# Value products of two key blocks in one batch, and maximum items placed unevenly around the batches

**Profiler page.** How to read it: one execution, slowest core, us unless ns; L and a number is a source line. 1 busy time by engine, 2 the same in 40 slices (tenths; PEclk the granted TensorE clock), 3 DMA queues, 4 the chain that set the end, 5 groups by cost and what they waited for, 6 DMA issues and landing times. The chain is left out here.

```text
span 1116.1 us, 19897 instructions
## 1 busy us (share of the span) xinstructions
PE 1018.1 (91%) x6818; PEld 438.6 (39%) x6818; DVE 833.5 (75%) x1593; ACT 679.4 (61%) x1325; POOL 219.9 (20%) x463
## 2 busy tenths in 40 slices
PE   6598999999999999999999999999999962999990
PEld 2253434343434334343434344333433231565650
DVE  5679888888888888888888888888884848222325
ACT  6312777777777777777677776777777743333332
POOL 7100111111111111111111111111111100455540
PEclk9776999999999999999999999999999985899995
DMA  8461020202111020202011020202110015111103
GB/s 220 50 199 45 1 54 1 54 3 53 25 30 41 15 54 2 55 2 53 15 41 38 17 55 1 54 2 53 31 39 11 4 62 205 34 39 41 39 31 115
DMA packets 23241, 52.57 MB, mean 47 GB/s; under 512 B 8460, under 2 KB 10892, under 8 KB 22248
## 3 DMA queue, kind: packets, MB, share of 16 engines
q1 hardware_dynamic: 18056, 42.35, 14.0%
q0 software_dynamic: 3936, 7.62, 2.5%
q10 hardware_dynamic: 1152, 1.35, 0.4%
HBM read 35.30 MB, written 12.98 MB: 43 GB/s over the span
## 5 line engine op out<-in xcount | busy, mean ns | idle before, releaser
L499 ACT ACTIVATE probs<-s_ps 128x512 f32<-128x512 f32 x1088 | 571.1, 604 | 249.7 <-PE s_ps L338 144.0
L428 DVE TENSOR_REDUCE red<-mx_ps 128x1 f32<-128x512 f32 x1024 | 634.7, 683 | 110.2 <-PE mx_ps L270 85.4
L365 PE MATMUL pv_ps<-probs,v_head 128*32 128x512 f32 x2048 | 272.8, 605 | 0.2 <-POOL probs L523 0.2
L267 PE MATMUL mx_ps<-k_up,q_up 111*128 111x512 bf16 (+3 forms) x640 | 225.9, 360 | 16.5 <-DMA q_up<-split 15.1
L338 PE MATMUL s_ps<-q_up,k_up 114*128 114x512 bf16 (+3 forms) x640 | 219.3, 349 | 1.3 <-ACT probs L499 1.3
L264 PE MATMUL mx_ps<-k_low,q_low 96*128 96x512 bf16 (+2 forms) x576 | 201.3, 351 | 3.2 <-DVE red L428 2.5
L341 PE MATMUL s_ps<-q_low,k_low 99*128 99x512 bf16 (+3 forms) x576 | 198.0, 346 | 4.1 <-ACT probs L499 2.0
L523 POOL TENSOR_SCALAR_AFFINE_SELECT probs<-probs 128x128 f32<-128x128 f32 x256 | 75.7, 296 | 613.3 <-ACT probs L499 612.1
L264 PEld LDWEIGHTS mx_ps<-k_low,q_low 96*128 96x128 bf16 x576 | 56.3, 98 | 146.9 <-DVE red L428 112.6
L267 PEld LDWEIGHTS mx_ps<-k_up,q_up 111*128 111x128 bf16 x640 | 63.1, 99 | 92.6 <-DVE red L428 48.8
L1439 DVE TENSOR_TENSOR hid<-sg,s_ps 128x512 f32<-128x512 f32 x39 | 26.8, 688 | 84.7 <-PE s_ps L1247 84.7
(11 more groups left out here) (219 smaller groups left out, 730.7 us busy)
## 6 DMA issues: line engine op xcount, KB each, us to landing
o_scratch<-o_head SPq DMA_DIRECT2D x13, 256.0 KB, 3.2
wg<-gate_cols SPq DMA_DIRECT2D x1, 2048.0 KB, 8.1
wu<-up_cols SPq DMA_DIRECT2D x1, 2048.0 KB, 12.5
wd<-down_cols SPq DMA_DIRECT2D x1, 2048.0 KB, 9.3
back<-y_rows SPq DMA_DIRECT2D x4, 512.0 KB, 5.4
q_scratch<-split SPq DMA_DIRECT2D x1, 1536.0 KB, 6.7
r_scratch<-split SPq DMA_DIRECT2D x1, 1536.0 KB, 9.9
k_scratch<-split SPq DMA_DIRECT2D x1, 1536.0 KB, 13.6
```

Of the source, the lines that this page charges most:

```text
L267: last = nc.tensor.matmul(bank[:, left:BANK], q_up[s][0:UP_MAX_ROWS, t * P:(t + 1) * P], k_up[s][0:UP_MAX_ROWS, k0 + left:k0 + BANK], star ...
L365: last = nc.tensor.matmul(bank[32 * c:32 * c + 32, :], v_head[s][:, kb, :], src, start=(kb == 0), stop=True, skip_group_check=True)
L428: nc.vector.reduce_max(red[:, s, j // NC, j % NC:j % NC + 1], bank, AX.X).then_inc(mx_read, 1)
L499: nc.scalar.activation(probs[:, n % PER_GROUP], score_bank(hd, n)[:], ACT.Exp, scale=SCALE).then_inc(s_read, 1)
```

**Starting point.**

- median of three runs: 1118.02 us (1117.55 to 1119.4)
- the profiled execution's own time: 1117.88 us
- its span: 1116.1 us
- TensorE busy: 1018.1 us (91%)
- VectorE busy: 833.5 us (75%)
- ScalarE busy: 679.4 us (61%)
- value products, L365: 272.8 us busy in 2048 records
- exponentials, L499: 571.1 us busy, 604 ns each
- item reductions, L428: 634.7 us busy, 683 ns each

**Task.**

```python
Q, K, V = x @ Wq, x @ Wk, x @ Wv                 # 16 heads, 8 columns each
term1 = einsum('bhqd,bhkd->bhqk', Q, K)
term2 = einsum('bhqd,kd->bhqk', Q, r)            # r: sinusoids by distance
scores = (term1 + u.K + rel_shift(term2 + v.r)) / sqrt(8)
attn = softmax(scores, axis=-1)                  # 2048 x 2048 for each head
out = einsum('bhqk,bhkd->bqhd', attn, V)
x = layernorm(x + out @ Wo + bo)
x = layernorm(x + experts(x))                    # top 2 of 8
```

**Patch.** Value products of two key blocks are issued together, eight tiles a batch or nine at the end of a group, six score tiles after the last of them. The special place of a head's first block is gone. The last nine tiles of a head are multiplied in the next head, after its sixth score tile. The items of the maximum follow a list of 17 counts, one for each score tile of a group: two before some tiles, none before others. The last head keeps its own list of places for its items.

```diff
-LAG = 4
-FIRST_LAG = 2
+LAG = 6
+VALUE_KEYS = 2
...
+ITEMS_AHEAD = (1, 1, 2, 1, 1, 1, 0, 1, 1, 2, 1, 0, 2, 1, 1, 0, 1)
+DUE = list(itertools.accumulate(ITEMS_AHEAD * NC))
+DUE = [d + (n >= TILES // NC - 1) for n, d in enumerate(DUE)]
...
             def pe_last_values(pe, hd):
-                for m in range(TILES - NC - 1, TILES):
+                for m in range(TILES - VALUE_KEYS * NC - 1, TILES):
                     pe_values(pe, hd, m)
...
                     while at < len(items) and (n >= last_head_at(items[at]) if hd.h == NH - 1 else
-                                               at * TILES < (n + 1) * (PAIRS + 1)):
+                                               at < DUE[n]):
...
-                    if n >= LAG + FIRST_LAG and n - LAG - FIRST_LAG == NC - 1:
-                        for m in range(NC):
-                            pe_values(pe, hd, m)
                     for g in range(TPC):
-                        for r in range(TPC):
+                        for r in range(0, TPC, VALUE_KEYS):
                             first = g * PER_GROUP + r * NC
-                            end = first + NC + (1 if r == TPC - 1 else 0)
-                            if n == end - 1 + LAG and first > 0:
+                            end = first + VALUE_KEYS * NC + (1 if r + VALUE_KEYS == TPC else 0)
+                            if n == end - 1 + LAG:
                                 for m in range(first, end):
                                     pe_values(pe, hd, m)
```

More of the change, by code:

```diff
@@ L4 @@
 from contextlib import ExitStack
+import itertools
 import numpy as np
```

**Forecast.** TensorE, busy 99.75 of 100 us, was taken to bound the head loop. Saving 1.7 us a head over 15 heads, 25 us, less 0.9 for the last batch and 1 for head-change stalls, it predicted 1094 us, 1087 to 1104.

**After the run.** Change in run time: -1.5%.

The changed kernel takes 1101.65 us (median of four runs, 1099.62 to 1102.0), the kernel before 1117.94 on the same chip. The ratio is 0.9848, 95% interval 0.9831 to 0.9865: a gain of 16.3 us. The forecast was 1094 us, 1087 to 1104. The profiled execution took 1102.0 us, its span is 1100.2 against 1116.1.

The account below looks back on a forecast made before the run.

Parts of the forecast that it names:

- The price of a turn: Head loop, TensorE: entry into a value batch 0.09 us plus exit 0.12, about 0.21; eight fewer turns save 1.7 a head.
- TensorE does not find the slots full: Head loop, eight-tile batches: two or three items wait in VectorE's four slots; VectorE idles some tenths, its work staying below TensorE's.
- the other side: Head loop: starved VectorE cannot catch up; TensorE waits 0.25 us in each of 120 batches, giving 1123 us; chance slower 0.06.
- the last was given little: Last head: little gain counted, because it has other limits.
- The forecast's terms: Whole kernel: 25 us saved over 15 heads, 0.9 us given back in the last batch, 1 us off for head-change stalls.
- The 0.9 us that the four more tiles of the last batch were to cost: Last head, after the last score: its last batch grows by four tiles, giving 0.9 us back.

**Why the prediction was right in direction and too high in size.**

**The main cause.** The change gains because it halves TensorE's turns between the bfloat16 products of scores and maxima and the float32 value products, from 16 to 8 a head. With the turns alone put back, and the pairs of key blocks, the lag of six score tiles and the places of the items kept, a steady head (one of the thirteen between the first and the last two) went from 49.19 to 51.11 us and the kernel from 1101.65 to 1130.86. The prediction named this cause.

**The price of a turn** was forecast at 0.21 us, 1.7 us a head. It is 0.23: the entry is 0.09 as forecast, but the exit costs 0.14 and not 0.12, for the second four tiles of a batch take 0.86 us (1.86 less 1.00) where the forecast had taken 0.88 from a batch with a short fifth tile behind it. With VectorE's reductions halved in both kernels a head shows this price undisturbed: 50.59 against 48.74 us, 1.86 by the means of thirteen heads. The Trainium skill, TensorEngine Tiling (Array Packing), section Key Properties, says that changing the tiling mode drains the engine; the value products go into 32-column parts of the array and the score products do not, and the 0.23 us a turn agree with it, though no run here parts the tiling from the type of the operands.

**The step that failed: "TensorE does not find the slots full".** The forecast let VectorE have two or three items of the maximum waiting in its four PSUM slots when a batch begins, saw no full slots, and so put no wait of TensorE there. In the changed kernel TensorE starts maximum products late, 0.41 us a head in four places, three of them in a row before one batch. With VectorE reading half the columns these delays vanish and the head falls by 0.45 us, while the head of the kernel before stays at 50.59. The mechanism is the one that the prediction put on the other side: VectorE idles at the long batches (0.78 and 0.93 us at the two looked at), has to catch up at 0.61 us an item against TensorE's 0.22 us a product, and its four slots are then full. Its size was a quarter of the turns' price, not all of it. So a steady head gained 1.86 - 0.45 = 1.41 us, 18.3 us over thirteen heads.

**The items' places.** The prediction gave them no term, and in the steady heads they are worth none: with the even places put back the kernel takes 1101.11 us and a head 49.13; with the uneven places alone a head takes 50.66 against 50.59. They neither carried the gain nor kept the slots from filling. In the last head but one they are not free, as the next paragraph shows.

**The last head but one was counted as a steady one, and the last was given little; together they lost 3.3 us (99.5 to 102.8).** The last head but one has no items of a head after the next, so its last dozen score tiles run without any, and there ScalarE, with three banks, is close to setting the pace. A batch of eight outlasts what stands in the banks: ScalarE idled 1.19 and 1.25 us at a batch, where it had idled 0.34. TensorE stood 2.23 us for the chain of the maximum, where it had stood 0.86. The product that waits for this chain now comes ahead of a value batch; before, it came behind one, which filled part of the wait. The uneven places alone, with the batches of before, bring the same wait of 2.22 us and cost this head 1.8 us, so not all of the loss is that of long batches. TensorE stood again for banks, and then, at the start of the last head, the granted clock fell. Timeline of TensorE, of before:

```profile
847.49 1.07 PE L365 MATMUL pv_ps<-probs,v_head 128*32 128x512 f32 x8
848.37 0.40 PE L356 MATMUL pv_ps<-probs,v_head 128*32 128x128 f32 x8
849.64 0.24 PE L299 MATMUL mx_ps<-id_b,m_parts 128*48 128x128 bf16 x1 [0.86 <-DVE m_parts L419]
```

Windows of the changed kernel (length, TensorE, weight loads, VectorE, ScalarE, GpSimd, granted clock, DMA), and its timeline:

```profile
843.00:847.00 4.00, 4.00 (x27) 1.15 (x27) 0.00 (x0) 1.04 (x3) 0.29 (x1) 0.57 0.00 0
```

```profile
830.88 0.24 PE L305 MATMUL mx_ps<-id_b,m_parts 128*48 128x128 bf16 x1 [2.23 <-DVE m_parts L422]
...
831.81 1.92 PE L371 MATMUL pv_ps<-probs,v_head 128*32 128x512 f32 x16
833.55 0.40 PE L362 MATMUL pv_ps<-probs,v_head 128*32 128x128 f32 x8
...
842.95 3.48 PE L371 MATMUL pv_ps<-probs,v_head 128*32 128x512 f32 x16
846.18 0.60 PE L362 MATMUL pv_ps<-probs,v_head 128*32 128x128 f32 x8
```

The same eight tiles took 1.74 us at 831.81 and 3.23 at 842.95, so 1.5 us of the loss are clock in these tiles alone. The kernel before kept the clock at 1.00 in the corresponding stretch. How the rest divides between the longer batches, the waits and the places, no run parts.

**The rest.** The forecast's terms add to about 1095 us, and not to 1094. Against them the thirteen steady heads fell short by about 3.6 us and the last two heads by about 5; the measured time still lies in the stated range, near its upper end. In the profiled executions the heads began 1.5 us later, with another granted clock on the way there (0.57 against 0.93 at 70 to 80 us). Behind the last exponential of the heads the changed kernel was 1.6 us faster (206.8 against 208.4), but this is no gain of the change: the kernel before with the uneven places alone, and that with halved reductions, take 206.9 us there. The 0.9 us that the four more tiles of the last batch were to cost do not show against these two; why, no run tells.

**What to carry to other kernels.**

Where one engine is busy all the time, read from start to start what a turn between two kinds of products costs it, and count the turns: here 0.23 us each, 16 a head. Before batches are made longer, follow the consumer's slots through a whole cycle of batch and catch-up, not only to the start of the batch: what the slower engine loses while it is starved can come back as full slots later, here as 0.45 us a head. And look at the heads that lack the usual filling work: there it counts whether a product that waits for another engine stands ahead of a batch or behind it.

**What the hardware showed beyond the expectation.**

The clock fell to 0.57 at 843 to 847 us, at the start of the last head, after a stretch in which TensorE had stood 2.23 us for the maximum's chain and several times for ScalarE's banks; from 847 to 857 us it was at 1.00 again. The Trainium skill, TensorE: Matmul & The Clock Gate, section What's actually happening, says that the throttled state is the default and that activity releases it; a fall between full and half speed (2.4 and 1.2 GHz) after such pauses agrees. The pauses alone do not bring it, though. In the kernel before with the uneven places alone TensorE stood 2.22 us for the same chain, and the clock stayed at 1.00. In the profiled executions such a fall, to 0.50 to 0.54 over 2 us, stands in the last two heads of all four kernels whose value products come six score tiles behind, also of the one with 16 turns a head, and of none of the three where they come four behind. What sets it off stays open. The eight tiles under the low clock took 1.5 us more than those at full clock.
